# Four graph layers on one core: TensorE multiplies the identity by itself into an unread bank at the stage borders

## The chip, the core and the metric

The kernel runs on one core of a Trainium2 chip. The core's engines are TensorE (PE in the rows, its weight loads PEld), VectorE (DVE), ScalarE (ACT), GpSimd (POOL) and SyncE (SP), which issues every data transfer here. The metric is the device time of one execution in microseconds (us). The kernel before takes 2250.46 us, the median of three executions (2249.43 to 2251.64).

## The reference

There are 4096 nodes with 256 features each, `x`, and a dense-stored sparse matrix `adj` of 4096 x 4096. Four layers follow each other, each one wrapped as `x = layernorm(x + layer(x, adj))`:

- layer 0: `relu(adj @ (x @ W) + b)`
- layer 1: `relu(adj @ sum_k(node[:, k] * (x @ W2[k])) + node @ b)` with `node = x @ W1`, 32 values of k
- layer 2: single-head graph attention with a mask from `adj > 0`, softmax over neighbours, then relu
- layer 3: four-head graph attention with leaky relu, softmax over the neighbours, heads side by side

## The kernel before

The kernel is written engine by engine. Each stage is a block: a program for each engine, with waits and increments on semaphores, and at the end of the block all engines meet before the next block begins. There are five blocks:

- `stage_first` (layer 0): the adjacency matrix comes in 8 strips of 16 chunks. For each chunk `c`, SP loads it, ACT rounds it to a half-precision part (`hi`, line 371), DVE makes the rest (`lo`, line 441) and a byte mask (line 449), and PE does 12 multiplications of 128x512 (line 568). In the first strip the rows of `x` are split too (lines 366 and 434). Split chunks lie in a ring of four. PE takes a chunk when its `lo` is there. The end of the stage turns the last strip and projects nodes (lines 596, 612).
- `stage_quadratic` (layer 1, first half): PE multiplies node tiles by pairs of weights (line 1127), DVE weighs and adds the sums out of PSUM (line 1093).
- `stage_second` (layer 1, second half): 16 blocks of rows, each of 8 chunks. Per chunk ACT and DVE split the loaded adjacency (lines 747 and 822) and, in block 0, the resident operand `S` as well (lines 786 and 921); PE does 8 pairs of a 512-wide and a 256-wide multiplication (lines 986 and 987). Behind a block, its rows are normalised by DVE into `xn` (line 870), turned by PE (four transposes, line 999), split by ACT and DVE into `xt_hi` and `xt_lo` (lines 763 and 877), and projected (12 multiplications in `project`, line 208). Blocks 0 to 14 have this done between the chunks of the next block. For the last block it stands alone at the end, followed by the maximum of the scores, which goes over PE twice (lines 1019 and 1021).
- `stage_softmax` (layer 2): the same shape with 16 blocks of 8 chunks. DVE scales the mask bytes (line 1399, four instructions a chunk), PE does 16 multiplications of 128x257 a chunk (line 1554). The rows behind a block run two blocks late, so two blocks are left over at the end: `project_block(nb - 2)`, then `turn(nb - 1)` (line 1563) and `project_block(nb - 1)`.
- `stage_attend` (layer 3): 16 passes (4 row blocks by 4 heads) of 8 chunks, each of 64 multiplications of 128x130 (lines 1993 and 1995). ACT and GpSimd make sign steps (lines 1216 and 1722), DVE makes two masks from them (lines 1805 and 1811) into a ring of three, and PE takes a chunk when its second mask is there. Its opening computes maxima over PE (lines 2000 to 2003).

An engine takes its own instructions in the order written. A wait on PE therefore holds all that is behind it, and an instruction ahead of a wait is done before the wait is looked at. PSUM has eight banks of 128x512 f32 (`ps[:, bank, :]`). `net.ident` is a 128x128 identity in f32 made by GpSimd at the start (line 355), with semaphore `ident_ready`.

The end of `stage_second` on PE reads, before the change:

```
            turn(end)
            project_block(end)
            pe.wait_ge(top_done, 1)
            pe.transpose(ps[0:1, 7, 0:P], k_top[:], net.ident[:]).then_inc(top_turned, 1)
            pe.wait_ge(top_done, 2)
```

where `turn` waits for `xn` and `project_block` for `xt_lo`.

Of the kernel before, what the change touches and what calls it, by code (L numbers as in the profile page):

```python
# [35 lines left out]
P = 128  # L36
# [176 lines left out]
def stage_first(net, x, adj_t, mask, x_new, w0, b0, w1, w1_t, b1, w_a_t, a2):  # L213
# [58 lines left out]
    with ExitStack() as ctx:  # L272
# [280 lines left out]
        def _(pe):  # L553
# [46 lines left out]
            def node(n):  # L600
# [13 lines left out]
                        m += 1  # L614
                last.then_inc(nodes, 1)

            for s in range(NS):
                for c in range(NC):
                    chunk(s, c)
                    if s and c == 4:  # L620
                        project_strip(s - 1)
                    if s == 2 and c == 6:
                        pe.wait_ge(wb_in, 32)
                        pe.wait_ge(ht_lo, HALVES)
                        for d in range(DC):
                            last = pe.matmul(ps[:, 7, d * D:d * D + D], w1t_sb[:, d * P:d * P + P], b1_sb[:],
                                             start=True, stop=True)
                        last.then_inc(wb, 1)
                    if s == 3 and c == 6:
                        pe.wait_ge(rep, 1)  # L630
                        pe.wait_ge(ht_lo, 2 * HALVES)
                        pe.matmul(ps[:, 7, 0:D], a_rep[:], wat[:], start=True, stop=True).then_inc(vec, 1)
                    if s and c == 13:
                        if s == 2:
                            pe.wait_ge(wb_sb, 1)
                        if s == 3:
                            pe.wait_ge(vec_done, 1)
                        turn(s - 1)
# [12 lines left out]
def stage_second(net, x_old, x_new, w_next):  # L651
# [55 lines left out]
    with ExitStack() as ctx:  # L707
# [260 lines left out]
        @blk.tensor  # L968
        def _(pe):
            def chunk(b, k):  # L970
                if b == 0:
                    pe.wait_ge(s_lo, k + 1)
                pe.wait_ge(lo_ready, b * K + k + 1)
                if k == 0:

                    at_least(pe, chain, (b - 2) * E + AT_RESID)
                for j in range(JC):
                    jt = k * JC + j
                    go, last_j = jt == 0, jt == nt - 1
                    for t in range(TB):  # L980
                        bank = TB * (b % 2) + t
                        part = slice(t * P, t * P + P)


                        if not last_j:
                            pe.matmul(ps[:, bank, :], hi[:, k % RING, j, part], S[:, jt, :], start=go, stop=False)  # L986
                        last = pe.matmul(ps[:, bank, 0:D], lo[:, k % RING, j, part], S[:, jt, 0:D],  # L987
                                         start=False, stop=False)
                        if last_j:
                            last = pe.matmul(ps[:, bank, :], hi[:, k % RING, j, part], S[:, jt, :],  # L990
                                             start=False, stop=True)
                last.then_inc(pe_done, 1)

            def turn(b):
                pe.wait_ge(chain, b * E + AT_TURNED)
                for t in range(TB):
                    for c in range(DC):
                        at = (t * DC + c) * P
                        last = pe.transpose(ps[:, 4, at:at + P], xn[:, b % 2, t, c * P:c * P + P], net.ident[:])
                last.then_inc(turned, 1)  # L1000

            def project_block(b):
                pe.wait_ge(chain, b * E + E)
                at_least(pe, v_ready, b * V_STEPS)
                at_least(pe, scored, b * SC)
                project(pe, net, 5, xt_hi, xt_lo, FW).then_inc(projected, 1)

            for b in range(nb):
                for k in range(K):
                    chunk(b, k)  # L1010
                    if k == 4 and b:
                        turn(b - 1)
                    if k == 6 and b:
                        pe.wait_ge(wlo_ready, 2)
                        project_block(b - 1)
            turn(end)
            project_block(end)
            pe.wait_ge(top_done, 1)
            pe.transpose(ps[0:1, 7, 0:P], k_top[:], net.ident[:]).then_inc(top_turned, 1)
            pe.wait_ge(top_done, 2)  # L1020
            pe.matmul(ps[:, 7, P:P + 1], net.ones4[0:1, :], k_one[:], start=True, stop=True).then_inc(top_turned, 1)


def plan_quadratic(ctx, net, w2):
# [30 lines left out]
def stage_quadratic(net):  # L1055
# [9 lines left out]
    with ExitStack() as ctx:  # L1065
        mm, chain = sems(ctx, nc, "q", "mm chain")
        blk = ctx.enter_context(nc.Block())

        @blk.sync
        def _(sp):  # L1070
            with sp.Fori(1, pairs // 2) as qq:
                for par in range(2):
                    q = qq * 2 + par
                    sp.wait_ge(net.q_lo, q - 1)
                    load_pair(net, sp, q, par)
            load_first_strip(net, sp, 1)

        @blk.scalar
        def _(act):
            with act.Fori(1, pairs // 2) as qq:  # L1080
                for par in range(2):
                    q = qq * 2 + par
                    act.wait_ge(mm, (q - 1) * nt)
                    weights_hi(net, act, q, par)

        @blk.vector
        def _(dve):
            def weigh(q, n, k, first=False):
                weight = NN[:, n, ds(2 * q + k, 1)]
                if first and k == 0:  # L1090
                    dve.tensor_scalar(acc[:, n], ps[:, n % 8, 0:D], weight, None, ALU.mult).then_inc(chain, 1)
                else:
                    dve.scalar_tensor_tensor(acc[:, n], ps[:, n % 8, k * D:(k + 1) * D], weight,  # L1093
                                             acc[:, n], ALU.mult, ALU.add).then_inc(chain, 1)

            def weigh_all(q, par, first=False):

                for n in range(0, nt, 2):
                    base = (q * nt + n) * 2
                    if n == 2 and par is not None:  # L1100

                        weights_lo(net, dve, q + 1, par)
                    for t in range(2):
                        dve.wait_ge(mm, q * nt + n + t + 1)
                        weigh(q, n + t, 0, first)
                    for t in range(2):
                        dve.wait_ge(chain, base + t + 1)
                        weigh(q, n + t, 1)

            weigh_all(0, None, True)  # L1110
            with dve.Fori(0, (pairs - 2) // 2) as qq:
                weigh_all(qq * 2 + 1, 0)
                weigh_all(qq * 2 + 2, 1)
            weigh_all(pairs - 1, None)

        @blk.tensor
        def _(pe):
            def pair(q, par, first):
                pe.wait_ge(net.q_lo, q + 1)
                for n in range(nt):  # L1120
                    if not first or n >= 8:
                        pe.wait_ge(chain, (q * nt + n - 8) * 2 + (2 if n % 2 else 3))
                    m = 0
                    for c in range(DC):
                        cols = slice(n * P, n * P + P)
                        for a, w in ((HT_hi, net.q_whi), (HT_hi, net.q_wlo), (HT_lo, net.q_whi)):
                            last = pe.matmul(ps[:, n % 8, :], a[:, c, cols], w[:, par, c], start=(m == 0),  # L1127
                                             stop=(m == 5))
                            m += 1
                    last.then_inc(mm, 1)  # L1130

            pair(0, 0, True)
            pair(1, 1, False)
            with pe.Fori(1, pairs // 2) as qq:
                pair(qq * 2, 0, False)
                pair(qq * 2 + 1, 1, False)


def plan_values(ctx, net):
# [80 lines left out]
def stage_softmax(net, x_old, x_new, w_next, a3, s_rows):  # L1220
# [47 lines left out]
    with ExitStack() as ctx:  # L1268
# [275 lines left out]
        def _(pe):  # L1544
# [21 lines left out]
            def project_block(b):  # L1566
# [2 lines left out]
                at_least(pe, scored, b)  # L1569
                project(pe, net, 5, xt_hi, xt_lo, XW).then_inc(projected, 1)  # L1570

            for b in range(nb):
                for k in range(K):
                    chunk(b, k)
# [14 lines left out]
                    if k == 1 and b >= 2:  # L1589
                        pe.wait_ge(wlo_ready, 2)  # L1590
                        project_block(b - 2)
            project_block(nb - 2)
            turn(nb - 1)
            project_block(nb - 1)


def plan_attend(ctx, net, mask, s_rows):
# [19 lines left out]
def stage_attend(net, x_old, out, s_rows):  # L1617
# [37 lines left out]
    with ExitStack() as ctx:  # L1655
# [332 lines left out]
        def _(pe):  # L1988
            def cell(h, k, t, j, slot, go=False, stop=False):
# [12 lines left out]
            pe.matmul(ps[:, 2, 256:256 + H], net.ones4[:], diag[:], start=True, stop=True).then_inc(top_turned, 1)  # L2002
            pe.transpose(ps[0:R, 0, 256:256 + P], net.s_all[:, 0, IT:nt].rearrange("p t h -> p (t h)"), net.ident[:])\
                .then_inc(rows_turned, 1)
            for n, (b, h) in enumerate(heads):
                for k in range(nq):
                    g = n * nq + k
# [79 lines left out]
```

## Time and profile before

| | before |
|---|---|
| median of three executions | 2250.46 us (2249.43 to 2251.64) |
| the profiled execution | 2251.57 us |
| its span, first to last instruction | 2249.8 us |
| mean granted TensorE clock | 0.984 |
| PE busy | 2171.2 us (97%), 17873 multiplications |
| DVE busy | 1743.4 us (77%) |
| ACT busy | 1046.0 us (46%) |
| GpSimd busy | 299.7 us (13%) |

A granted clock of 1.00 is TensorE's level of 2.4 GHz, 0.50 its level of 1.2 GHz. Matmuls are pipelined: a row's duration is longer than the distance between the starts of two of them, and the distance is what a row of many costs. The profiled execution is 1.77 us longer than its span; this is the time around the first and the last instruction.

### The profile page before, as it was taken

To read this page: it belongs to the slowest core of one execution; us is meant where nothing else is said; L and a number is where in the kernel's file an instruction comes from. 1 tells how busy PE (TensorE), PEld (TensorE's weight loads), DVE (VectorE), ACT (ScalarE), POOL (GpSimd) and SP (SyncE) were. 2 spreads that over 40 slices of the span, in tenths; PEclk is the share of its full clock that TensorE was granted. 3 is DMA by queue.
4 is the path that set the end of the run, shared out by engine and by line. 5 is a ranking of instruction groups with operands and counts; after the bars stand their busy time and mean duration, and the time that the engine had idled before them with its cause. 6 is when DMAs were issued, how large, how long until landed. Compare 5 with 4: busy or idle time off the path is not lost. (4 is left out here: it accounts for less than half of the span.)

```text
span 2249.8 us, 45409 instructions
## 1 busy us (share of the span) xinstructions
PE 2171.2 (97%) x17873; PEld 1442.0 (64%) x17873; DVE 1743.4 (77%) x3632; ACT 1046.0 (46%) x1394; POOL 299.7 (13%) x72
## 2 busy tenths in 40 slices
PE   8999999999999999999999999799997999999996
PEld 3544446444444444444666666588886999999996
DVE  8888885666676666666767676678876899999998
ACT  6444443000000000001556565334575999999995
POOL 0000000000000000000000000000000465766663
PEclk9999999999999999999999999899998999999999
DMA  9878883000000000100776767233351021130311
GB/s 341 265 244 278 250 267 105 29 10 11 19 10 10 19 10 10 47 0 20 211 224 197 221 196 221 78 89 95 104 181 58 17 80 49 58 96 24 102 40 39
DMA packets 206718, 243.17 MB, mean 108 GB/s; under 512 B 10603, under 2 KB 171693, under 8 KB 206509
## 3 DMA queue, kind: packets, MB, share of 16 engines
q1 hardware_dynamic: 206508, 240.46, 34.3%
q8 instruction: 122, 2.00, 0.4%
q14 instruction: 88, 0.71, 0.1%
HBM read 206.80 MB, written 33.62 MB: 107 GB/s over the span
## 5 line engine op out<-in xcount | busy, mean ns | idle before, releaser
L1093 DVE SCALAR_TENSOR_TENSOR acc<-ps,NN,acc 128x256 f32<-128x256 f32 x992 | 426.5, 478 | 194.3 <-PE ps L1127 174.5
L1993 PE MATMUL ps<-V,m_pos 128*128 128x130 f16 x4096 | 480.5, 219 | 22.9 <-DVE u L1822 11.5
L1995 PE MATMUL ps<-V,m_neg 128*128 128x130 f16 x4096 | 480.5, 222 | 0.0
L1216 ACT ACTIVATE step<-s_bc,s_less 128x1024 int8<-128x1024 f32 x452 | 473.8, 1135 | 9.1 <-DVE m_neg L1811 8.8
L1993 PEld LDWEIGHTS ps<-V,m_pos 128*128 128x128 fp8e5 x4096 | 404.4, 99 | 25.9 <-issue 13.6
L1995 PEld LDWEIGHTS ps<-V,m_neg 128*128 128x128 fp8e5 x4096 | 394.0, 96 | 0.0
L1127 PE MATMUL ps<-w2hi,HT_hi 128*128 128x512 f16 x1024 | 388.1, 379 | 0.8 <-PEq L272 0.8
L1127 PE MATMUL ps<-w2hi,HT_lo 128*128 128x512 f16 x1024 | 388.1, 379 | 0.0
L1127 PE MATMUL ps<-w2lo,HT_hi 128*128 128x512 f16 x1024 | 388.1, 379 | 0.0
L1722 POOL TENSOR_SCALAR step<-s_bc,s_less 128x1024 int8<-128x1024 f32 x60 | 298.5, 4976 | 474.6 <-DVE m_neg L1811 473.7
L986 PE MATMUL ps<-S,hi 128*128 128x512 f16 x992 | 327.3, 381 | 5.2 <-DVE lo L822 5.2
L1045 ACT ACTIVATE w2hi<-w2raw 128x1024 f16<-128x1024 f32 x16 | 16.9, 1054 | 566.9 <-PE ps L1127 566.9
L987 PE MATMUL ps<-S,lo 128*128 128x256 f16 x1024 | 277.5, 274 | 0.0
L1805 DVE SCALAR_TENSOR_TENSOR m_pos<-step,pat,M 128x256 uint32<-128x256 uint32 x512 | 242.4, 533 | 7.4 <-POOL step L1722 4.0
L1554 PE MATMUL ps<-V,scaled_mask 128*128 128x257 f16 x2048 | 238.6, 276 | 4.4 <-DVE scaled_mask L1399 3.7
L1554 PEld LDWEIGHTS ps<-V,scaled_mask 128*128 128x128 bf16 x2048 | 198.9, 98 | 38.3 <-DVE scaled_mask L1399 8.1
L568 PE MATMUL ps<-hi,X_hi 128*128 128x512 f16 x512 | 194.8, 380 | 7.9 <-DVE lo L441 7.9
L822 DVE SCALAR_TENSOR_TENSOR lo<-raw,hi 128x1024 f16<-128x1024 f32 x128 | 155.1, 1221 | 55.6 <-ACT hi L747 55.5
L371 ACT ACTIVATE hi<-raw 128x1024 f16<-128x1024 f32 x128 | 134.3, 1056 | 134.4 <-PE ps L568 97.2
L568 PE MATMUL ps<-lo,X_hi 128*128 128x512 f16 x512 | 194.8, 380 | 0.0
L568 PE MATMUL ps<-hi,X_lo 128*128 128x512 f16 x512 | 194.7, 380 | 0.0
L1315 POOL MEMSET WhB<- 128x16 f32 x1 | 0.1, 126 | 1443.1 <-POOLq L707 1443.1
(226 smaller groups left out, 2503.7 us busy)
## 6 DMA issues: line engine op xcount, KB each, us to landing
raw<-in_adj_t SPq DMA_DIRECT2D x256, 512.0 KB, 4.9
mask<-m SPq DMA_DIRECT2D x64, 256.0 KB, 5.5
raw<-mask SPq DMA_DIRECT2D x128, 128.0 KB, 2.1
M<-mask SPq DMA_DIRECT2D x32, 512.0 KB, 4.8
w2raw<-in_w SPq DMA_DIRECT2D x32, 256.0 KB, 2.9
xr<-x SPq DMA_DIRECT2D x32, 256.0 KB, 5.2
x<-xn SPq DMA_DIRECT2D x32, 256.0 KB, 4.8
s_bc<-s_rows SPq DMA_DIRECT2D x16, 512.0 KB, 4.0
```

What stands on the lines that cost most here:

```text
L568: last = pe.matmul(ps[:, bank, :], a[:, jt, cols], m[:, g % RING, j], start=jt == 0 and i == 0, stop=jt == nt - 1 and i == len(pairs) - 1)
L822: dve.scalar_tensor_tensor(lo[:, k % RING], raw[:, k % RING], UP_ADJ, hi[:, k % RING], ALU.mult, ALU.subtract).then_inc(lo_ready, 1)
L986: pe.matmul(ps[:, bank, :], hi[:, k % RING, j, part], S[:, jt, :], start=go, stop=False)
L987: last = pe.matmul(ps[:, bank, 0:D], lo[:, k % RING, j, part], S[:, jt, 0:D], start=False, stop=False)
L1093: dve.scalar_tensor_tensor(acc[:, n], ps[:, n % 8, k * D:(k + 1) * D], weight, acc[:, n], ALU.mult, ALU.add).then_inc(chain, 1)
L1127: last = pe.matmul(ps[:, n % 8, :], a[:, c, cols], w[:, par, c], start=(m == 0), stop=(m == 5))
L1216: return act.activation(net.step[:, g % AHEAD, :, j], net.s_bc[:, h % 2].rearrange("p (r i) -> p r i", i=RB), ACT.Sign, bias=net.s_less[:, ...
L1554: last = pe.matmul(ps[:, b % 2 * TB + t, 0:D + 1], scaled[:, k % RING, j, t * P:t * P + P], V[:, jt, q], start=jt == 0 and q == 0, stop=jt ...
L1722: pool.tensor_scalar(step[:, g % AHEAD, :, QJ - 1], s_bc[:, h % 2].rearrange("p (r i) -> p r i", i=RB), net.s_less[:, jt:jt + 1, h], -1.0, ...
L1805: last = dve.scalar_tensor_tensor(m_pos[:, slot, :, j].bitcast(U32), step[:, g % AHEAD, :, j].bitcast(U32), net.pat[:, jt, h].bitcast(U32) ...
L1993: pe.matmul(ps[:, t, 0:W2], m_pos[:, slot, t // 2, j, part].bitcast(F8), V[:, jt, h, 0].rearrange("p q f -> p (q f)"), start=go, stop=stop)
L1995: return pe.matmul(ps[:, t, W2:2 * W2], m_neg[:, slot, t // 2, j, part].bitcast(F8), V[:, jt, h, 1].rearrange("p q f -> p (q f)"), start=F ...
```

## The change

A function `fill` issues multiplications of the identity by itself, 128x128 in f32, into the first 128 columns of a bank. No instruction reads what they write before it is overwritten, they carry no semaphore, and apart from the first group they wait for nothing. They stand in PE's program at eleven places: 16 before the first chunk of `stage_first` (behind a wait for the identity), 14 before the first chunk of `stage_second`, 27, 6, 3 and 7 in its end, 3 before the first chunk of `stage_softmax`, 9, 21, 6 and 3 in its end, and 17 before the first chunk of `stage_attend`: 132 in all. Nothing is taken out or moved.

```diff
+            pe.wait_ge(ident_ready, 1)
+            fill(pe, net, 7, 16)
             for s in range(NS):
                 for c in range(NC):
                     chunk(s, c)
...
+            fill(pe, net, 7, 14)
             for b in range(nb):
                 for k in range(K):
                     chunk(b, k)
...
                         project_block(b - 1)
+            fill(pe, net, 0, 27)
             turn(end)
+            fill(pe, net, 0, 6)
             project_block(end)
+            fill(pe, net, 0, 3)
             pe.wait_ge(top_done, 1)
             pe.transpose(ps[0:1, 7, 0:P], k_top[:], net.ident[:]).then_inc(top_turned, 1)
             pe.wait_ge(top_done, 2)
             pe.matmul(ps[:, 7, P:P + 1], net.ones4[0:1, :], k_one[:], start=True, stop=True).then_inc(top_turned, 1)
+            fill(pe, net, 0, 7)
...
+def fill(pe, net, bank, count):
+
+    for _ in range(count):
+        pe.matmul(net.ps[:, bank, 0:P], net.ident[:], net.ident[:], start=True, stop=True)
...
+            fill(pe, net, 7, 3)
             for b in range(nb):
                 for k in range(K):
                     chunk(b, k)
...
                         project_block(b - 2)
+            fill(pe, net, 0, 9)
             project_block(nb - 2)
+            fill(pe, net, 0, 21)
             turn(nb - 1)
+            fill(pe, net, 0, 6)
             project_block(nb - 1)
+            fill(pe, net, 0, 3)
...
+            fill(pe, net, 7, 17)
             for n, (b, h) in enumerate(heads):
                 for k in range(nq):
                     g = n * nq + k
```

## Rows read from the trace of the kernel before

**Rows 1.** Busy time by stretch: PE, PEld, DVE, ACT, POOL (instructions), PE clock, DMA.

```profile
1065.10:1069.70 4.60, 4.60 (x15) 2.16 (x16) 4.60 (x5) 4.60 (x6) 0.00 (x0) 0.50 0.63 181
1070.00:1080.00 10.00, 10.00 (x64) 6.01 (x62) 9.90 (x14) 7.61 (x10) 0.00 (x0) 1.00 0.57 171
...
1432.00:1452.00 20.00, 10.80 (x47) 8.00 (x48) 11.09 (x41) 6.27 (x11) 0.14 (x2) 0.50 0.29 76
```

**Rows 2.** Timeline, first stage's start: start, duration, engine, line, operation [idle before].

```profile
6.57 1.23 DVE L441 SCALAR_TENSOR_TENSOR lo<-raw,hi 128x1024 f16<-128x1024 f32 x1 [1.08 <-ACT hi L371]
...
7.95 0.58 PE L568 MATMUL ps<-hi,X_hi 128*128 128x512 f16 x1 [7.95 <-DVE lo L441]
...
20.58 1.22 DVE L441 SCALAR_TENSOR_TENSOR lo<-raw,hi 128x1024 f16<-128x1024 f32 x1
```

**Rows 3.** Line 568 alone in one stretch: PE, PEld (instructions), PE clock, DMA.

```profile
7.00:22.75 15.75, 14.80 (x61) 6.36 (x62) 1.00 1.06 372
```

**Rows 4.** Timeline, start of the second stage.

```profile
1061.50 1.06 ACT L786 ACTIVATE S<-acc 128x1024 f16<-128x1024 f32 x1 [83.40 <-PEq L1065]
...
1065.10 0.58 PE L986 MATMUL ps<-S,hi 128*128 128x512 f16 x1 [5.20 <-DVE lo L822]
...
1077.41 1.22 DVE L822 SCALAR_TENSOR_TENSOR lo<-raw,hi 128x1024 f16<-128x1024 f32 x1
...
1080.38 0.38 PE L986 MATMUL ps<-S,hi 128*128 128x512 f16 x1
```

**Rows 5.** Timeline, turn and projection of an earlier block of the second stage.

```profile
1418.90 0.60 PE L999 MATMUL ps<-ident,xn 128*128 128x128 f32 x4
...
1424.45 0.37 PE L208 MATMUL ps<-w_hi,xt_hi 128*128 128x258 f32 x1
...
1425.86 0.28 PE L208 MATMUL ps<-w_hi,xt_lo 128*128 128x258 f32 x1
```

**Rows 6.** Timeline, end of the second stage.

```profile
1435.45 1.11 PE L999 MATMUL ps<-ident,xn 128*128 128x128 f32 x4 [6.70 <-DVE xn L870]
...
1437.98 0.58 PE L208 MATMUL ps<-w_hi,xt_hi 128*128 128x258 f32 x1 [1.41 <-DVE xt_lo L877]
...
1440.51 0.42 PE L208 MATMUL ps<-w_hi,xt_lo 128*128 128x258 f32 x1
...
1442.60 0.58 PE L1021 MATMUL ps<-k_one,ones 1*128 1x1 f32 x2 [0.37 <-DVE k_one L955]
...
1444.00 0.69 DVE L894 TENSOR_TENSOR V<-v,V 128x514 f16<-128x514 f32 x1
```

**Rows 7.** Timeline, start of the softmax stage.

```profile
1446.21 19.96 PE L1554 MATMUL ps<-V,scaled_mask 128*128 128x257 f16 x152 [3.02 <-DVE scaled_mask L1399]
...
1453.55 1.13 DVE L1399 TENSOR_SCALAR scaled_mask<-raw,q 128x256 bf16<-128x256 uint8 x4
```

**Rows 8.** Line 1554 alone in one stretch, columns as in rows 3.

```profile
1446.00:1456.20 10.20, 9.99 (x65) 7.74 (x66) 0.70 0.55 142
```

**Rows 9.** Timeline, end of the softmax stage.

```profile
1714.62 0.39 PE L208 MATMUL ps<-w_hi,xt_hi 128*128 128x264 f32 x1 [2.74 <-DVE xt_lo L1455]
...
1722.56 1.11 PE L1563 MATMUL ps<-ident,xn 128*128 128x128 f32 x4 [5.13 <-DVE xn L1448]
...
1725.08 0.59 PE L208 MATMUL ps<-w_hi,xt_hi 128*128 128x264 f32 x1 [1.41 <-DVE xt_lo L1455]
...
1727.67 0.42 PE L208 MATMUL ps<-w_hi,xt_lo 128*128 128x264 f32 x1
```

**Rows 10.** Timeline, start of the attend stage.

```profile
1735.67 0.29 PE L1993 MATMUL ps<-V,m_pos 128*128 128x130 f16 x1 [4.47 <-DVE m_neg L1811]
...
1760.08 1.24 DVE L1209 TENSOR_TENSOR V<-v,V 128x1040 f16<-128x1040 f32 x1 [5.09 <-ACT V L1203]
```

**Rows 11.** Timeline, f32 multiplications and f32 transposes inside busy stretches.

```profile
116.97 1.13 PE L626 MATMUL ps<-b,w1t 32*128 32x256 f32 x4
...
380.88 1.09 PE L596 MATMUL ps<-ident,xn 128*128 128x128 f32 x8 [0.73 <-DVE xn L497]
```

## The prediction

> **What bounds the kernel now.** I read the granted clock by stretches first, because the change adds TensorE work and takes none away: all that it can win is the clock. In [rows 1] the reader is to see two speeds. At a granted clock of 0.50, the 1.2 GHz level, PE counts 15 multiplications in 4.60 us, although it is never idle; at 1.00, the 2.4 GHz level, it counts 64 of the same in 10.00 us, so about half the time for each. The last row is the whole border between the second stage and the softmax stage: 20 us at the lower level. Then I read the timeline of each border, for what PE waits for there and what waits for PE. PE is idle for 7.95 us at the start [rows 2], 5.20 [rows 4], 6.70 [rows 6], 3.02 [rows 7], 5.13 [rows 9] and 4.47 us [rows 10], each time for DVE, and works slowly afterwards. Inside the stages before attend PE sets the pace, as its 10.00 of 10.00 us busy show for one of them [rows 1]; in attend it is ACT and DVE, as its first pass shows, where DVE stands 5.09 us for ACT while no PE work is late [rows 10]. The chain that ended last, followed back, begins only at the attend stage, so the borders before it have to be read from their timelines.
>
> **What a fill costs.** No row shows this instruction. An f32 multiplication appears as two instructions, and two of 256 columns (four instructions) take 1.13 us; less the 0.28 of a last one [rows 5], that is 0.21 each, so about 0.11 for 128 columns [rows 11]. Eight f32 transposes with the same identity, of 128 columns, take 1.09 us, four take 0.60 [rows 5, 11], so one more costs 0.12. I take 0.12, being the same operand and width, and two instructions a fill: 0.24 us, with 0.22 and 0.25 as ends. At the lower level four transposes take 1.11 us [rows 6]; less the 0.42 of a last one that is 0.23 each, so 0.46 us a fill.
>
> The Trainium skill, "TensorE: Matmul & The Clock Gate", section "Back-to-back issue gap", gives for an isolated multiplication of 128 columns a distance of 128/2.4 + 2.5 ns, some 56 ns, hence 0.11 us a fill (an estimate by that page); the f32 row here shows twice that per instruction. By the page's figure 27 fills would end after 3.0 us of the 6.70 us wait and 21 after 2.3 of 5.13, the clock could fall in the rest, and a sum without the gains of those two ends would be 3.3 us in place of 6.9. I go by the row.
>
> **Part by part.** The hand-over from DVE to PE is 0.15 us: `lo` ends at 7.80, PE starts at 7.95 [rows 2].
>
> *First stage, 16 fills.* PE can begin when the identity is there, some 6 us before the first chunk. Begun at the lower level, 16 x 0.46 = 7.4 us would end up to 1 us after 7.95; with the clock rising midway they end before it. Either way the first chunk then runs at the upper level. The gain is not the whole slow stretch: chunk 5's `lo` ends at 20.58 + 1.22 = 21.80 [rows 2], DVE and the loads ahead of it do not wait for PE, and PE takes chunk 5 now at its 61st multiplication, the last that is counted up to 22.75 [rows 3], so about 22.65. Earliest start 21.95: gain 0.70 us. Ends: 0 and 0.9. PE paces the rest of the stage, so this is kept.
>
> *Second stage, 14 fills.* The block opens at 1061.50, the first chunk at 1065.10: 3.60 us for 14 x 0.24 = 3.36. It fits. Chunk 5 is the limit again: its `lo` ends at 1078.63, so PE can start at 1078.78, now 1080.38 [rows 4]. Gain 1.60 us. DVE has no gap up to there that PE causes.
>
> *Its end, 27, 6, 3 and 7 fills.* 27 x 0.24 = 6.5 us, under the 6.70 us wait. Four transposes at 1.11 become 0.60: 0.51. The projection, 1437.98 to 1440.51 + 0.42, is 2.95; in an earlier block, 1424.45 to 1425.86 + 0.28, it is 1.69: 1.26 [rows 5, 6]. ACT, DVE and the next block stand behind both, so 1.77 us. Six fills are 1.44 for a wait of 1.41 us: cost 0.05. The last seven, 1.68 us from 1443.18, end at 1444.86, DVE's last operation at 1444.69 [rows 6]: cost 0.17, as all engines meet there.
>
> *Softmax start, 3 fills.* 0.72 us in a 3.02 us wait. Chunk 4 is limited by DVE, which ends its mask at 1454.68; PE takes it at its 65th multiplication, about 1456.15 [rows 7, 8]. Earliest 1454.83: gain 1.3 us. Ends 0 and 1.45.
>
> *Softmax end, 9, 21, 6 and 3 fills.* Nine are 2.2 us in a wait of 2.74. 21 are 5.0 us in 5.13, and the projection ahead of them ends sooner. Turn 0.51; projection 1725.08 to 1727.67 + 0.42 = 3.01 against 1.69: 1.32 [rows 5, 9]. Behind it comes the attend stage's opening: 1.83 us; six fills cost 0.05 again.
>
> *Attend start, 17 fills.* 4.1 us in 4.47. Nothing: in the first pass PE waits again for DVE, which waits for ACT [rows 10]; if the fills overran by 3 us, that later wait would take them in.
>
> Sum: 0.70 + 1.60 + 1.77 + 1.30 + 1.83 = 7.20, less 0.05 + 0.17 + 0.05 = 0.27: 6.9 us. Against the profiled execution, 2251.57 (span 2249.8 and 1.77 around it), that is 2244.7; the median shown is 1.1 lower, which makes 2243.6. I say 2244.2.
>
> **The rivals.**
>
> *The fills run slow (ends slower).* If f32 fills neither lift nor hold the clock, each long group overruns its wait at 0.46 us a fill, because PE must finish it before it looks at the work behind. Where in a group the clock falls no row shows; I take the middle for those that begin quick. 27 fills are then 9.5 us in a 6.70 wait: 2.8 late. 21, slow from the start, 9.7 in 5.13: 4.5. Two groups of six, 2.8 in 1.41: 2.7 together. Seven, 3.2 from 1443.18: 1.7. Fourteen, half slow, 4.9 in 3.6: 1.3. Sixteen: 1.0. Sum 14.0 us late: 2265.6. It decides once the 27 and the 21 are both slow, 7.3 us, which is more than all the gains at the other borders. For it: no stretch shows f32 multiplications alone lifting the clock, and the 20 us of [rows 1] hold a projection and four transposes without a rise. Against it: those 20 us are idle for almost half. Chance 0.12.
> The Trainium skill, "Perfetto Trace Analysis", section "Engine Utilization", halves TensorE's peak output rate for f32 in low and high parts; a fill would then stream half of what an f16 multiplication does in the same time. If that is too little for the clock, the time is the 2265.6 of this rival.
>
> *Some borders stay slow.* If the two ends are not held but the three starts are: 0.70 + 1.60 + 1.30 = 3.6 gained, some 0.3 to 1 lost by overrun: 2248. The ends are the likelier to fail, being broken up by waits. Chance 0.17.
>
> *The change does not do what it says.* The fills end early, or the clock falls by what PE did before them, and rises where it does now: 0, up to 0.3 for the tail: 2250.5. Chance 0.08.
>
> *Planned.* All five borders quick. For it: at 0.24 us no group ends more than 0.17 us behind its wait, so PE has work through nearly all of them. Chance 0.63.
>
> **How the numbers follow.** 0.2% is 4.5 us, about what a measurement can tell from no change. Faster by more needs under 2246.0. Planned gives that nearly always (0.61 of 0.63), two or three held borders sometimes (0.03 of 0.17): faster 0.64. The rest of those and the case without effect: same 0.24. Slow fills: slower 0.12. The planned case alone runs from 2242.0 (all upper ends, 8.5 us, off the median) to 2246. The slow stretches of before need not be as long in each execution as in the profiled one, which the 2.2 us between the three shown allow for: low end 2241.5. The high end takes in the other two: 2251.0. Outside lie the slow fills and a little more, under 2 in 10.
> The Trainium skill, "TensorE: Matmul & The Clock Gate", section "What's actually happening", says that the slow opening differs from run to run and that no fixed count of slow multiplications should be fitted; no row here shows a second execution.
>
> **What would show it.** The granted clock at 1.00 from 1061 to 1080 and through both ends; transposes in 0.60 and projections in 1.7 us there; PE waiting for DVE's `lo` at chunk 5 of the second stage and for the scaled mask at chunk 4 of the softmax stage, which now never happens; the attend stage the same length, begun 7 us earlier. It is wrong if fills stand more than 0.3 us apart, if line 999, 1563 or 986 starts straight behind a fill in place of behind DVE, or if the second stage's first 16 multiplications still take 5 us.

## The result, and the profile after

| | before, beside it | after |
|---|---|---|
| median | 2250.78 us (10 executions, 2249.43 to 2251.84) | 2244.28 us (10 executions, 2243.75 to 2249.24) |
| the profiled execution | 2251.57 us | 2244.0 us |
| its span | 2249.8 us | 2242.2 us |
| mean granted TensorE clock | 0.984 | 0.994 |

The ratio is 0.9973, with a 95% interval from 0.9964 to 0.9982, so the gain is small but clear of the noise: 6.5 us by the medians, 2244.28 us where 2244.2 us was forecast. TensorE's busy time rose from 2171.2 to 2193.2 us and its multiplications by 264, two instructions for each of the 132 fills. One execution of one of the experiments' kernels ran at a granted clock of 0.556 from end to end, 3822.97 us, and stands in none of the times below.

First the clock by stretches of the trace after, columns as in [rows 1].

```profile
1.50:6.90 5.40, 5.37 (x25) 5.37 (x26) 1.29 (x2) 2.32 (x4) 0.32 (x4) 1.00 0.86 294
6.90:7.95 1.05, 1.05 (x9) 1.05 (x9) 1.05 (x2) 0.52 (x1) 0.00 (x0) 1.00 0.99 331
...
1065.00:1070.00 5.00, 5.00 (x33) 3.03 (x31) 5.00 (x6) 5.00 (x7) 0.00 (x0) 1.00 0.77 221
...
1432.00:1450.00 18.00, 15.14 (x122) 12.94 (x121) 11.95 (x37) 4.50 (x9) 0.14 (x2) 1.00 0.27 89
...
1725.00:1727.70 2.70, 2.70 (x15) 2.70 (x14) 2.67 (x6) 0.14 (x1) 0.00 (x0) 0.50 0.66 226
1727.70:1729.10 1.40, 1.40 (x14) 1.40 (x14) 1.33 (x6) 0.74 (x1) 0.00 (x0) 1.00 0.00 0
```

The stretch behind the second stage's opening holds 33 multiplications in 5.00 us where [rows 1] have 15 in 4.60, and the whole border into the softmax stage stands at 1.00 where [rows 1] show 0.50. The first two lines carry a warning: the clock column says 1.00 in both, but 25 instructions in 5.40 us are 0.216 us each, the pace of the lower level, and 9 in 1.05 us are 0.117. At the very start of a trace the distance of equal instructions tells more than the clock column. The last two lines are the fills ahead of the attend stage, the one place where the clock fell in this execution although fills ran; they are taken up below.

Then the timelines of the three starts of stages, the rows that answer to [rows 2, 4, 7].

```profile
1.53 6.62 PE L1149 MATMUL ps<-ident 128*128 128x128 f32 x32 [1.53 <-POOL ident L355]
7.99 0.38 PE L568 MATMUL ps<-hi,X_hi 128*128 128x512 f16 x1
20.27 1.22 DVE L441 SCALAR_TENSOR_TENSOR lo<-raw,hi 128x1024 f16<-128x1024 f32 x1
21.64 0.38 PE L568 MATMUL ps<-hi,X_hi 128*128 128x512 f16 x1
...
1060.44 1.06 ACT L788 ACTIVATE S<-acc 128x1024 f16<-128x1024 f32 x1 [83.39 <-PEq L1072]
1060.46 3.36 PE L1149 MATMUL ps<-ident 128*128 128x128 f32 x28 [1.63 <-PEq L1072]
1076.35 1.22 DVE L824 SCALAR_TENSOR_TENSOR lo<-raw,hi 128x1024 f16<-128x1024 f32 x1
1077.71 0.38 PE L988 MATMUL ps<-S,hi 128*128 128x512 f16 x1 [0.31 <-DVE lo L824]
...
1441.78 7.34 PE L1567 MATMUL ps<-V,scaled_mask 128*128 128x257 f16 x64 [0.30 <-DVE scaled_mask L1412]
1449.19 1.14 DVE L1412 TENSOR_SCALAR scaled_mask<-raw,q 128x256 bf16<-128x256 uint8 x4
1450.39 14.79 PE L1567 MATMUL ps<-V,scaled_mask 128*128 128x257 f16 x130 [1.27 <-DVE scaled_mask L1412]
```

Each start now has a wait for VectorE that before did not have: at chunk 5 of the first stage (its `lo` ends at 21.49, TensorE goes on at 21.64, the hand-over of 0.15 us behind it), at chunk 5 of the second (0.31 us) and at chunk 4 of the softmax stage (1.27 us). Last the ends of the second and of the softmax stage, the rows that answer to [rows 6, 9].

```profile
1425.92 6.19 PE L1149 MATMUL ps<-ident 128*128 128x128 f32 x54
1432.78 0.66 PE L1001 MATMUL ps<-ident,xn 128*128 128x128 f32 x4 [0.67 <-DVE xn L872]
1433.28 1.50 PE L1149 MATMUL ps<-ident 128*128 128x128 f32 x12
1434.85 0.38 PE L208 MATMUL ps<-w_hi,xt_hi 128*128 128x258 f32 x1
...
1436.29 0.28 PE L208 MATMUL ps<-w_hi,xt_lo 128*128 128x258 f32 x1
...
1438.15 0.38 PE L1027 MATMUL ps<-k_one,ones 1*128 1x1 f32 x2 [0.37 <-DVE k_one L957]
1438.45 1.83 PE L1149 MATMUL ps<-ident 128*128 128x128 f32 x14
...
1716.93 0.66 PE L1576 MATMUL ps<-ident,xn 128*128 128x128 f32 x4 [1.51 <-DVE xn L1461]
1717.42 1.50 PE L1149 MATMUL ps<-ident 128*128 128x128 f32 x12
1719.00 0.39 PE L208 MATMUL ps<-w_hi,xt_hi 128*128 128x264 f32 x1
...
1720.45 0.28 PE L208 MATMUL ps<-w_hi,xt_lo 128*128 128x264 f32 x1
```

The 27 fills (54 instructions) are over 0.67 us before TensorE takes `xn`, and the projection takes 1434.85 to 1436.29 + 0.28 = 1.72 us, where [rows 6] have 2.95. In the softmax stage the 21 fills are over 1.51 us before its last turn, and the projection takes 1719.00 to 1720.45 + 0.28 = 1.73 us, where [rows 9] have 3.01.

How far each mark stands ahead of before, and what the step between two marks is worth beside the term of the prediction:

| mark | ahead of before, us | step, us | forecast |
|---|---|---|---|
| first stage, chunk 5 on PE (22.70, 21.64) | 1.07 | 1.07 | 0.70 |
| second stage, its opening (1061.50, 1060.44) | 1.07 | 0 | 0 |
| second stage, chunk 5 (1080.38, 1077.71) | 2.67 | 1.60 | 1.60 |
| its last projection begun (1437.98, 1434.85) | 3.13 | 0.46 | 0.46 (0.51 less 0.05) |
| projection read by VectorE (1440.96, 1436.61) | 4.35 | 1.22 | 1.26 |
| single operations of the maximum (1442.60 of 0.58, 1438.15 of 0.38) | 4.65 | 0.30 | 0 |
| softmax stage, first chunk (1446.21, 1441.78) | 4.43 | -0.22 | -0.17 |
| its last turn (1722.56, 1716.93) | 5.63 | 1.20 | 1.30 |
| its last projection begun (1725.08, 1719.00) | 6.08 | 0.45 | 0.46 |
| attend stage, first second-mask done (1735.62, 1728.27) | 7.35 | 1.27 | 1.32 |
| last instruction (span 2249.8, 2242.2) | 7.55 | 0.20 | 0 |

These are steps of one execution. In a second trace of after, taken later, the first second-mask is done 6.63 us ahead in place of 7.35: the softmax start gives 0.62 there in place of 1.20, and the other steps up to that mark are within 0.1 of the table.

### The profile page after: what moved, and what is told of

It is laid out like the page before. It is cut to its first block and busy times, and to the rows that moved or that the text cites. A ratio compares the mean times of both kernels' runs of the same rounds, so it can differ in the third digit from the quotient of the medians.

```text
span 2242.2 us, 45937 instructions
## 1 busy us (share of the span) xinstructions
PE 2193.2 (98%) x18137; PEld 1467.6 (65%) x18137; DVE 1743.2 (78%) x3632; ACT 1045.9 (47%) x1394; POOL 300.3 (13%) x72
## 5 line engine op out<-in xcount | busy, mean ns | idle before, releaser
L2011 PE MATMUL ps<-V,m_pos 128*128 128x130 f16 x4096 | 478.8, 219 | 19.1 <-DVE u L1840 11.7
```

What stands on the lines that cost most here:

```text
L2011: pe.matmul(ps[:, t, 0:W2], m_pos[:, slot, t // 2, j, part].bitcast(F8), V[:, jt, h, 0].rearrange("p q f -> p (q f)"), start=go, stop=stop)
```

## The experiments

**The same fills with almost nothing in them.** If any instruction on TensorE holds the clock, four columns are enough.

```diff
-        pe.matmul(net.ps[:, bank, 0:P], net.ident[:], net.ident[:], start=True, stop=True)
+        pe.matmul(net.ps[:, bank, 0:4], net.ident[:], net.ident[:, 0:4], start=True, stop=True)
```

> The 132 fills stay, at the same places, but each multiplies 4 columns in place of 128. Theory clock (the gain is the granted clock, which the work of the fills holds up): the fills end early, the long waits are idle again, the granted clock falls at the borders as it did before, and the time is that of the kernel before within 2.5 us, 2248.5 to 2251.5; the turn at the end of the second stage takes 1.1 us again and the projection 2.9. Rival presence (it is enough that PE has instructions to run ahead of the real ones): 2243 to 2246 as with the full fills.

Measured: 2260.00 us (5 executions, 2257.92 to 2260.59), ratio 1.0040 [1.0026, 1.0055]: slower than the kernel before, which I had not expected: the thin fills were to end early. The trace of this kernel, clock by stretches and then timeline:

```profile
1429.30:1435.70 6.40, 6.40 (x55) 6.34 (x53) 4.30 (x14) 5.12 (x9) 0.00 (x0) 0.93 0.00 0
1436.10:1442.00 5.90, 5.85 (x28) 5.85 (x29) 1.28 (x2) 1.88 (x2) 0.00 (x0) 0.50 0.13 44
```

```profile
1.52 6.99 PE L1149 MATMUL ps<-ident 128*128 128x4 f32 x32 [1.52 <-POOL ident L355]
...
1429.29 6.44 PE L1149 MATMUL ps<-ident 128*128 128x4 f32 x54
1436.15 1.11 PE L1001 MATMUL ps<-ident,xn 128*128 128x128 f32 x4 [0.42 <-DVE xn L872]
1437.06 2.56 PE L1149 MATMUL ps<-ident 128*128 128x4 f32 x12
1439.48 0.56 PE L208 MATMUL ps<-w_hi,xt_hi 128*128 128x258 f32 x1
...
1727.77 1.09 PE L1576 MATMUL ps<-ident,xn 128*128 128x128 f32 x4
```

Two things are to be seen. The 54 thin instructions take 6.44 us, the 54 full ones of after 6.19. The thin group has three slow distances at its end; as long as the clock holds, both kinds stand 0.112 us apart, so the columns streamed do not enter into the price. And TensorE is busy for all of the 6.40 us, yet the clock falls near their end and stays at 0.50, so turn and projection are as slow as before. In the first stage the 32 thin instructions stay at the lower level's pace to their end (6.99 us), where the full ones of after had come up at about 6.9. At the lower level a thin instruction costs some 0.21 us (12 in 2.56), the groups overrun their waits, and the turn at the end of the softmax stage (last line) begins straight behind a fill, with no wait for VectorE at all, 5.21 us behind before. That is the "fills run slow" rival of the prediction come true, in a kernel made by leaving out the streamed columns. So a busy TensorE in the profile was not enough here; what was multiplied mattered.

**The starts alone and the ends alone.** The one kernel keeps the fills of 16, 14, 3 and 17, the other those of 27, 6, 3, 7, 3, 9, 21, 6 and 3 (the softmax start's 3 are in both).

```diff
-            fill(pe, net, 0, 27)
             turn(end)
-            fill(pe, net, 0, 6)
             project_block(end)
-            fill(pe, net, 0, 3)
...
```

> Only the fills ahead of the first chunks (16, 14, 3 and 17) are left, those in the ends of the stages are out. Theory clock: the first two starts keep their gains, 0.7 to 1.0 and 1.6 us; the three fills ahead of the softmax stage find the clock down and cannot bring it up in 0.7 to 1.4 us, so chunk 4 there gains nothing; the seventeen gain nothing. 2248.0 plus or minus 0.8, that is 2.3 to 2.6 us under before. Rival additive (each place brings its own part, the softmax start 1.3 included): 2246.8. Rival presence: the starts alone bring all, 2244.

Starts: 2247.99 us (10 executions, 2246.66 to 2253.74), ratio 0.9991 [0.9982, 1.0001]. The median is on the expected value, but the interval reaches 1, as three executions took over 2252 us; what the starts give is read from the trace.

```diff
-            fill(pe, net, 7, 16)
             for s in range(NS):
...
-            fill(pe, net, 7, 14)
             for b in range(nb):
...
-            fill(pe, net, 7, 17)
             for n, (b, h) in enumerate(heads):
```

> Only the fills in the ends of the second and the softmax stage are left (27, 6, 3, 7 and 9, 21, 6, 3) and the 3 ahead of the softmax stage; the 16, 14 and 17 are out. Theory clock: 1.8 + 0.3 - 0.2 at the end of the second stage, 1.2 at the softmax start, 1.7 at the softmax end: 4.8 us under before, 2246.0 plus or minus 0.8. The opening of the second stage comes when it did before (ACT's first operation at 1061.2 to 1061.8), its first chunk takes 4.9 us. If the gains of the ends came from work having started earlier at the starts, less than 4 us.

Ends: 2246.55 us (10 executions, 2245.74 to 2248.34), ratio 0.9981 [0.9972, 0.9991], inside what was expected. The profiled execution was the one of 3822.97 us, whose trace can be compared with nothing, so the same kernel was profiled once more:

> The ends alone once more (27, 6, 3, 7, 3, 9, 21, 6, 3 fills, none at the two starts and none ahead of the attend stage), for a trace that can be read. If the terms of the sum stand by themselves: the second stage's opening and its chunk 5 as before (within 0.5 us of 1061.50 and 1080.38), its turn and projection 1.5 to 1.7 us quicker together, the softmax start 1.2 us, the softmax end 1.7 us, the first m_neg 4.4 to 4.9 us ahead of before. If the ends were only quick because the starts had changed what the clock saw earlier, turn and projection show 0.50 as before and the first m_neg is less than 2 us ahead.

That execution took 2245.29 us. The end of the second stage in the two traces, the starts alone and then the ends alone:

```profile
1432.64 1.11 PE L1001 MATMUL ps<-ident,xn 128*128 128x128 f32 x4 [6.70 <-DVE xn L872]
1435.16 0.58 PE L208 MATMUL ps<-w_hi,xt_hi 128*128 128x258 f32 x1 [1.41 <-DVE xt_lo L879]
...
1437.69 0.42 PE L208 MATMUL ps<-w_hi,xt_lo 128*128 128x258 f32 x1
```

```profile
1435.39 0.66 PE L1000 MATMUL ps<-ident,xn 128*128 128x128 f32 x4 [0.68 <-DVE xn L871]
1435.89 1.50 PE L1147 MATMUL ps<-ident 128*128 128x128 f32 x12
1437.46 0.39 PE L208 MATMUL ps<-w_hi,xt_hi 128*128 128x258 f32 x1
...
1438.90 0.28 PE L208 MATMUL ps<-w_hi,xt_lo 128*128 128x258 f32 x1
```

With the starts alone the end is that of before to the hundredth (waits of 6.70 and 1.41 us, a turn of 1.11), begun 2.81 us earlier. With the ends alone it begins where before began it, at 1435.39, and runs quick. The gains stand by themselves: at the first chunk of the softmax stage the starts alone are 2.60 us ahead and the ends alone 1.82, together 4.42; after is 4.43 ahead, and 4.27 in its second trace, so the agreement to a hundredth is luck. Behind that the 3 softmax fills are in both kernels and can't be added. The ends alone have their first second-mask 5.02 us ahead, a little over the 4.4 to 4.9 expected, because the softmax start there gained 1.5 us. With the starts alone the softmax start gained 0.87 us, from 2.60 ahead at its first chunk to 3.47 at the last turn, where nothing was expected: the 3 fills begin slow there (six instructions in 1.62 us), and yet chunk 4 waits for VectorE (0.58 us).

**Half of every group.** 8, 7, 13, 3, 1, 3, 1, 4, 10, 3, 1 and 8 fills in the same places.

```diff
-            fill(pe, net, 0, 27)
+            fill(pe, net, 0, 13)
             turn(end)
-            fill(pe, net, 0, 6)
+            fill(pe, net, 0, 3)
             project_block(end)
...
```

> Every group of fills is halved (8, 7, 13, 3, 1, 3, 1, 4, 10, 3, 1, 8). Theory clock, where the wait has to be filled to its end: the clock falls in the second half of the long waits, the two turns and projections are slow again, and most of the gain goes: 2247 to 2250. Rival (it is enough that PE was busy somewhere in the wait): the clock holds, 2243.5 to 2245.5.

2247.85 us (10 executions, 2245.41 to 2250.14), ratio 0.9985 [0.9976, 0.9995], a time as expected. The end of its second stage:

```profile
1433.25 0.66 PE L1001 MATMUL ps<-ident,xn 128*128 128x128 f32 x4 [3.80 <-DVE xn L872]
1433.74 1.01 PE L1149 MATMUL ps<-ident 128*128 128x128 f32 x6
1435.32 0.58 PE L208 MATMUL ps<-w_hi,xt_hi 128*128 128x258 f32 x1 [0.57 <-DVE xt_lo L879]
...
1437.85 0.42 PE L208 MATMUL ps<-w_hi,xt_lo 128*128 128x258 f32 x1
```

The turn is still quick behind 3.80 us of idling, which was not expected, but the projection, which starts 2.07 us later, is slow again (0.42 an instruction). At the second stage's start the half group kept the whole gain: 1.60 us from the opening to chunk 5, which came 2.20 us ahead, against 2.67. At the ends they lost it but for the one turn: the first second-mask is 3.41 us ahead, against 7.35.

**Without the fills of the attend stage.**

```diff
-            fill(pe, net, 7, 17)
             for n, (b, h) in enumerate(heads):
```

> The changed kernel without the 17 fills ahead of the attend stage. Theory (that start is not on the path, ACT and DVE set it): within 0.6 us of the changed kernel, 2243.7 to 2244.9, with the first attend chunks slow at a granted clock of 0.50 and PE still waiting over 3 us for the second mask in the first pass. Rival (the start matters): 1.4 us slower, 2245.7. Rival (the 17 cost something, as they end behind the first second mask): 0.8 us faster, 2243.5.

2245.06 us (10 executions, 2243.86 to 2250.55), ratio 0.9977 [0.9968, 0.9986]. After itself was timed again beside it:

> The changed kernel again, beside the others on this chip: 2244.3 plus or minus 0.7.

2244.97 us (11 executions, 2243.06 to 2249.26), ratio 0.9971 [0.9962, 0.9980]. The 17 fills are worth nothing that can be measured: without them TensorE waits 4.47 us for the first second-mask and again 4.41 us later in the first pass.

**What now holds up chunk 4 of the softmax stage.** Three kernels went after the 1.27 us. `WEIGHTS` says behind which chunk VectorE and ScalarE prepare the next stage's weights; moving it to the last chunk frees VectorE for the masks. First this in the kernel before, without any fill, to see that it is worth nothing by itself:

```diff
-    WEIGHTS = K // 2
+    WEIGHTS = K - 1
```

> The kernel before, without any fill; in the second and in the softmax stage DVE and ACT prepare the next weights at chunks 6 and 7 of the first block in place of chunks 3 and 4. Theory clock with a DVE limit (a slow PE hides DVE's preparation, so this limit counts only once PE is quick): no change, 2250.0 to 2251.5. Rival (DVE's preparation delays the first block anyway): 1 to 2 us faster.

2250.36 us (10 executions) against 2250.97, ratio 0.9998 [0.9988, 1.0007]: no difference, as expected. Then the same with the fills (14 for 16 at the start, 28 for 27, 5 for 7 at the tail, none ahead of the attend stage):

> The changed kernel with the weights of the next projection prepared at chunks 6 and 7 in place of 3 and 4 in the second and the softmax stage, and with 14, 28 and 5 fills in place of 16, 27 and 7 (start, second end, its tail) and none ahead of the attend stage. Theory clock with a DVE limit: PE no longer waits for the mask of chunk 4 in the softmax stage, 1.3 us, and for chunk 5 of the second stage, 0.5 us; the shorter tail gives 0.2: 2.0 us under the changed kernel, 2242.3 plus or minus 0.7. Rival (the wait only moves, to the chunk at which the preparation now stands): within 0.5 us of the changed kernel.

2245.66 us (7 executions, 2242.22 to 2247.80), ratio 0.9972 [0.9961, 0.9983]: a miss by 3.4 us. VectorE's timeline at the softmax start says where one part of it went:

```profile
1439.96 4.29 DVE L1412 TENSOR_SCALAR scaled_mask<-raw,q 128x256 bf16<-128x256 uint8 x16 [0.33 <-PEq L709]
1448.39 3.25 DVE L1412 TENSOR_SCALAR scaled_mask<-raw,q 128x256 bf16<-128x256 uint8 x12 [4.14 <-DMA raw<-mask]
```

The weight steps are out of the way, and VectorE waits 4.14 us for the fifth chunk's mask bytes instead; the wait turned into another, and the first second-mask comes 0.6 us before that of after, where 2.0 us had been forecast. The load stands on SyncE's queue behind those of the next weights. So these were moved behind the mask loads (with 5 tail fills, none ahead of attend, and `WEIGHTS` as above):

```diff
-            sp.dma_start(y[:], w_next.rearrange("(c p) f -> p c f", p=P)).then_inc(w_in, 16)
-            for v, a in enumerate(a3):
-                sp.dma_start(a3_bc[:, v], a.rearrange("(o f) -> o f", o=1).broadcast_to([P, D])).then_inc(a3_in, 16)
             for b in range(nb):
...
                 for k in range(K):
+                    if b == 0 and k == 4:
+                        sp.dma_start(y[:], w_next.rearrange("(c p) f -> p c f", p=P)).then_inc(w_in, 16)
...
```

> After, with WEIGHTS = K-1 in the second and the softmax stage, the softmax stage's loads of the next weights, the attention vectors and the first x rows issued behind the mask loads of chunks 4 to 7 instead of ahead of them, 5 tail fills instead of 7 and none ahead of the attend stage. If what still holds up chunk 4 of the softmax stage is first VectorE's weight steps (they waited 1.72 us for a_bc) and then the mask load queued behind the weight loads (4.14 us when the weight steps had been moved alone), both go: no wait of TensorE at chunk 4 over 0.3 us, the softmax turn 6.9 to 7.7 us ahead of before, first m_neg 8.6 to 9.4 us ahead, 2241.5 to 2243 in executions whose attend stage takes 514 us and 4.4 us more in the others. If the mask load itself takes that long whatever is queued ahead of it, TensorE still waits 1 us or more there and the first m_neg is 7.9 to 8.2 us ahead, as with the weight steps moved alone.

2244.18 us (11 executions, 2242.02 to 2249.73), ratio 0.9972 [0.9963, 0.9981]. TensorE's timeline of this kernel:

```profile
1440.65 12.70 PE L1570 MATMUL ps<-V,scaled_mask 128*128 128x257 f16 x112 [0.29 <-DVE scaled_mask L1415]
1454.26 14.57 PE L1570 MATMUL ps<-V,scaled_mask 128*128 128x257 f16 x128 [0.91 <-DVE scaled_mask L1415]
```

112 multiplications, seven chunks, now run through without a wait; 0.91 us come back at the eighth, behind the weight steps, which now wait 3.17 us for a load of theirs. The last turn of the softmax stage is 7.13 us ahead of before and the first second-mask 8.87, both inside what was expected, 1.5 us better than after. Of the eleven executions eight took 2242.0 to 2245.1 us, where 2241.5 to 2243 was expected. The median does not show the 1.5 us: the attend stage, next, scatters by more.

**The two lengths of the attend stage.** From its first second-mask to the last instruction it takes 514.15 us in the trace of before and 513.96 in that of after, but 518.49 in the second trace of after, 518.46 with the starts alone and 518.22 in the miss above; 512.9 to 514.6 in the six others that can be read. The profiled execution of the miss (2247.69 us) so lost 4.3 us in the attend stage; two of its seven executions took the 2242.2 us that were forecast, and which length the median one had, no trace shows. GpSimd's sign steps in the second trace of after:

```profile
1785.85 15.42 POOL L1740 TENSOR_SCALAR step<-s_bc,s_less 128x1024 int8<-128x1024 f32 x2 [3.22 <-DVE m_neg L1829]
...
1850.51 15.42 POOL L1740 TENSOR_SCALAR step<-s_bc,s_less 128x1024 int8<-128x1024 f32 x2 [3.23 <-DVE m_neg L1829]
```

and GpSimd's and VectorE's in the first:

```profile
1784.87 12.96 POOL L1740 TENSOR_SCALAR step<-s_bc,s_less 128x1024 int8<-128x1024 f32 x2 [3.22 <-DVE m_neg L1829]
...
1815.70 15.42 POOL L1740 TENSOR_SCALAR step<-s_bc,s_less 128x1024 int8<-128x1024 f32 x2 [3.23 <-DVE m_neg L1829]
```

```profile
1822.60 1.27 DVE L1829 SCALAR_TENSOR_TENSOR m_neg<-step,full,M 128x1024 uint32<-128x1024 uint32 x1
1827.48 2.52 DVE L1823 SCALAR_TENSOR_TENSOR m_pos<-step,pat,M 128x256 uint32<-128x256 uint32 x4 [3.61 <-POOL step L1740]
```

A pair of steps in 15.42 us holds one of 11.7; 46 or 47 of a stage's 60 steps take 3.7 to 4.3, the others 5.8 to 9.3. The one begun at 1815.70 ends with VectorE's wait, 3.61 us after VectorE ran out of work: about what a whole step takes, as if it had done nothing while VectorE was busy. Each of the three long stages has two such steps and each of the eight short ones a single one, and VectorE waits twice for 3.6 us in place of once; that is most of the 4.4 us. Why the phase falls one way or the other the runs don't settle. The Trainium skill, "SBUF — State Buffer", section "SBUF: two separate sides", has GpSimd and a VectorE operation with two SBUF inputs share a port pair that the one that starts first holds for its whole instruction while the other blocks; the 3.61 us fit that, but no run here tried the step without VectorE beside it.

It matters for the times, as far as they can be told apart without a trace of each: 1 of 10 and 2 of 11 executions of after stand above 2248 us, 3 of 10 with the starts alone above 2252, 2 of 10 without the attend fills and 3 of 11 of the last kernel above 2248; of 79 executions of the kernel before, timed beside these, none is 4 us above the others (2249.35 to 2253.11).

## Why the prediction was right, and where its sizes were off

**The price of a fill.** 54 instructions in 6.19 us are 0.115 each, 28 in 3.36 are 0.120, both with the last one's tail: 0.23 to 0.24 us a fill where I took 0.24, and 0.43 at the lower level (25 full ones in 5.40, 12 thin ones in 2.56) where I took 0.46. The bracket from the transposes and the 256-column f32 rows held, the second by luck: four instructions have three distances, not four, and the 0.28 us taken off is not their tail, which is 0.37 us in the trace. The distances there are 0.32 and twice 0.22, so the 0.21 is right and its working is not. The Trainium skill, "TensorE: Matmul & The Clock Gate", section "Back-to-back issue gap", has isolated multiplications of 128 columns stand 56 ns apart, ones of few columns some 25, and a stream of weight loads and multiplications of 128 columns some 81 ns; the trace of after has f16 multiplications of 130 columns start 0.058 us apart in the attend stage, near the first of these figures and not the last, while the f32 identity stands 0.112 apart with 128 columns and with four. The weight load beside it lasts 192 ns in the median for the fill and 97 ns for the attend rows; that it sets the distance is argued from these numbers and the thin fills, not isolated.

**That the fills hold the clock.** The rival with a chance of 0.12 needed the 27 and the 21 both slow. They were not: [rows 6, 9] had turns of 1.11 us, after has 0.66 and 0.66, both behind a wait for VectorE (0.67 and 1.51 us). The Trainium skill, "Perfetto Trace Analysis", section "Engine Utilization", halves the peak rate for f32; that did not lead to the rival's 2265.6 us. The thin fills show about what the rival would have cost: 9 us by their median, against the 14 us worked out for it. One of the prediction's own signs of being wrong, fills more than 0.3 us apart, did show at two places: at the start of the program, where it had reckoned with fills at the lower level, and at the attend start, below.

**The first stage's start**: forecast 0.70, measured 1.07. Of this 0.31 is not the clock's: the `lo` of chunk 5 ended at 21.49 in place of 21.80, before TensorE had had any say in it, and in the ends alone, which have no fills there, chunk 5 on TensorE still moved by 0.23. The fills themselves end at about 7.9 and hold chunk 0 to 7.99 although its `lo` was there at 7.53; as forecast this costs nothing, since chunk 5 waits for its `lo` anyway.

**The two ends**: turns 0.46 net of the six fills, twice; projections 1.22 and 1.27 for 1.26 and 1.32. What I left out were the two single operations of the maximum, 0.30 us. At the upper level the first takes 0.27 us in place of 0.37, the second 0.38 in place of 0.58. The tail cost 0.22 for 0.17.

**The softmax start**: 1.20 for 1.30, with the wait where it was forecast. But the prediction took VectorE's mask to come at a fixed distance from the stage's beginning. It stands behind weight steps that wait for a load, `a_bc`: 1.72 us in this trace, 2.36 in the second one of after, where TensorE waits 1.77 us at chunk 4 and the gain is 0.62. So the term is right for one execution and half of it for another.

**The attend start.** 17 fills were to cost nothing and win nothing, and so it was. In the first trace they did not even keep the clock: it fell to 0.50 behind three single operations with waits of 0.92 and 0.62 us ahead of them and only came back at 1727.70, while nothing but fills ran. The group in the first trace:

```profile
1723.68 5.59 PE L1149 MATMUL ps<-ident 128*128 128x128 f32 x34
```

In the second trace, with the same waits ahead of it, the clock held:

```profile
1724.41 3.96 PE L1149 MATMUL ps<-ident 128*128 128x128 f32 x34
```

In the first the group ended 0.8 us behind the mask, and the next wait took that in, at 5.25 us (4.76 before); in the second TensorE waits 0.68 us for the mask. What decides between the two no run shows.

**The sum**: 7.20 less 0.27 was forecast ahead of the attend stage, 6.9 us; 7.35 is measured, 7.55 at the end. It was short by 0.37 and 0.30 at two terms and long by 0.10 at a third. The second trace has 6.63. That the median came out within 0.1 us of the forecast is closer than this sum could promise, and luck. The low end of the range rests on upper ends of 8.5 us, but the ends that the prediction states add up to 7.6. What it did not foresee at all is the second length of the attend stage, against "the attend stage the same length": 518.50 us in the second trace of after, and some executions near 2249 us.

## What to carry to other kernels

Work for an idle engine is a gain only where the work behind the gap is on the path and a clock was lost in the gap: read both from the timeline, and look for the wait that ends the gain (here chunk 5, 5 and 4). Such a filler has to be priced from the nearest row of the same type and must end before the wait it fills; test a cheap variant before believing it, as being busy was not enough here. When a wait is removed, look at the next one on the queue that feeds it: here it went from TensorE to VectorE's order, then to a load, then to the eighth chunk.

## What the runs showed of the hardware

- TensorE busy for 6.40 of 6.40 us with four-column f32 multiplications lost its clock; busy for 6.19 us with 128-column ones it kept it.
- Full f32 fills alone also raise it: at the start of the program (0.216 to 0.117 us an instruction at about 6.9 us) and at 1727.70. The thin ones at the start of the program did not (32 in 6.99 us).
- Streamed columns do not enter the price of an f32 multiplication this short: 0.112 us from start to start with four columns and with 128, at the upper level.
- A sign step of GpSimd takes 3.7 us, and up to 11.7 beside a VectorE that does not pause. The attend stage has two lengths some 4.4 us apart (512.9 to 514.6 and 518.2 to 518.5 us), with one such step in the short ones and two in the long ones.
